# One reduction over 19 lanes for VectorE's adds and folds, and three of seven pair chunks split into rounded part and rest by GpSimd

**Profiler page.** The page is one execution under the profiler, slowest core; times in us unless marked ns, Lnnn a source line. Parts: engine busy times, 40 slices in busy tenths (PEclk is TensorE's granted clock), DMA queues, the critical chain, the costliest instruction groups (busy, mean ns, idle before and its releaser), DMA issues.

```text
span 653.7 us, 13225 instructions
## 1 busy us (share of the span) xinstructions
PE 640.2 (98%) x2641; PEld 485.2 (74%) x2641; DVE 556.1 (85%) x1400; ACT 542.6 (83%) x1893; POOL 380.1 (58%) x341
## 2 busy tenths in 40 slices
PE   6889999999999999999999999999999999999998
PEld 6567777777777777777777777777777777786673
DVE  1687998989889889898998988989889889898982
ACT  4178898998989989899898898998989989898851
POOL 6765575666655666656767565666655656333530
PEclk9889999999999999999999999999999999999999
DMA  6172033021130221303202123032130220201100
GB/s 228 23 209 91 12 93 100 13 92 42 61 98 12 91 71 34 97 11 91 88 18 96 28 74 99 12 91 52 51 98 11 91 87 18 95 4 63 71 1 0
DMA packets 29801, 42.75 MB, mean 65 GB/s; under 512 B 16772, under 2 KB 25468, under 8 KB 27313
## 3 DMA queue, kind: packets, MB, share of 16 engines
q1 hardware_dynamic: 24019, 41.18, 19.7%
q0 software_dynamic: 5632, 1.35, 2.4%
q10 hardware_dynamic: 130, 0.00, 0.0%
HBM read 39.23 MB, written 1.91 MB: 63 GB/s over the span
## 4 chain that ended last, share of the span: by engine, by line
PE 90%; DVE 3%; ACT 2%; DMA 2%; issue 2%; POOL 1%; SPq 0%; DVEq 0%; ACTq 0%
PE y_ps L775 21%; PE y_ps L776 21%; PE y_ps L777 21%; PE x_ps L761 14%; PE s_ps L785 5%; ACT prod L506 1%; PE y_ps L864 1%; POOL gathered L446 1%; DMA x_shifted<-x_scratch 1%; PE y_ps L866 1%; PE y_ps L865 1%; PE y_ps L882 1%; DVE acc_v L643 1%; PE y_ps L810 1%; PE y_ps L871 1%
## 5 line engine op out<-in xcount | busy, mean ns | idle before, releaser
L506 ACT ACTIVATE prod<-y_ps,x_rows 128x128 f32<-128x128 f32 x1216 | 339.2, 397 | 44.5 <-PE y_ps L777 37.4
L775 PE MATMUL y_ps<-w_hi,x_hi 128*128 128x512 f32 (+1 forms) x640 | 308.8, 483 | 1.8 <-ACT x_hi L479 1.2
L421 POOL TENSOR_TENSOR acc_g<-acc_g,prod 128x512 f32<-128x512 f32 x128 | 172.9, 1351 | 175.5 <-ACT prod L506 174.2
L776 PE MATMUL y_ps<-w_lo,x_hi 128*128 128x512 f32 (+1 forms) x640 | 249.9, 390 | 0.0
L777 PE MATMUL y_ps<-w_hi,x_lo 128*128 128x512 f32 (+1 forms) x640 | 249.3, 390 | 0.0
L636 DVE SCALAR_TENSOR_TENSOR acc_v<-y_ps,x_rows,acc_v 128x128 f32<-128x128 f32 x768 | 215.4, 342 | 5.2 <-PE y_ps L777 2.8
L411 POOL DMA_INDIRECT gathered<-in_table,rows_now x168 | 179.5, 1068 | 54.1 <-issue 31.7
L643 DVE TENSOR_TENSOR acc_v<-acc_v,prod 128x512 f32<-128x512 f32 (+1 forms) x192 | 135.6, 706 | 53.8 <-ACT prod L506 53.2
L775 PEld LDWEIGHTS y_ps<-w_hi,x_hi 128*128 128x128 f32 x640 | 120.6, 188 | 45.8 <-ACT x_hi L479 1.8
L776 PEld LDWEIGHTS y_ps<-w_lo,x_hi 128*128 128x128 f32 x640 | 121.0, 189 | 40.6 <-issue 0.3
L777 PEld LDWEIGHTS y_ps<-w_hi,x_lo 128*128 128x128 f32 x640 | 120.4, 188 | 25.7
(11 more groups left out here) (80 smaller groups left out, 285.6 us busy)
## 6 DMA issues: line engine op xcount, KB each, us to landing
x_shifted<-x_scratch SPq DMA_DIRECT2D x20, 1228.5 KB
x_rep<-x_scratch SPq DMA_DIRECT2D x21, 175.5 KB
x_diag<-x_rows SPq DMA_DIRECT2D x176, 7.5 KB
gathered<-in_table,rows_now POOLq DMA_INDIRECT x168
S<-in_w SPq DMA_DIRECT2D x6, 416.0 KB, 7.7
w_raw<-in_w SPq DMA_DIRECT2D x1, 1344.0 KB, 7.2
x_scratch<-gathered SPq DMA_DIRECT2D x21, 58.5 KB
wt_sb<-in_wt SPq DMA_DIRECT2D x1, 768.0 KB
```

Source lines behind the costliest of these rows:

```text
L421: nc.gpsimd.tensor_tensor(acc_g[:, tp, 0:width], acc_g[:, tp, 0:width], prod[:, SLOT[c], 0:width], ALU.add).then_inc(g_op, 1)
L506: last = nc.scalar.activation(into[:, i * CROSS:(i + 1) * CROSS], y_bank(c)[:, i * CROSS:(i + 1) * CROSS], ACT.Copy, scale=x0_rows[:, par, ...
L775: mm(y, hi, w1_hi[:, w], start=True, stop=False)
L776: mm(y, hi, w1_lo[:, w], start=False, stop=False)
```

**Starting point.**

- median of three runs: 654.56 us
- the profiled execution: 655.51 us
- its span: 653.7 us
- TensorE busy: 640.2 us (98%)
- VectorE busy: 556.1 us (85%)
- ScalarE busy: 542.6 us (83%)
- GpSimd busy: 380.1 us (58%)
- the chain that ended last, share of TensorE: 90%

**Computes.**

```python
e = jnp.stack([tbl_0[ids[:, 0]], ..., tbl_38[ids[:, 38]]], axis=1)  # 512 x 39 x 16
# three cross layers, each 128 wide; x0 = xk = e at the start
for W in [f0, f1, f2]:
    z = jnp.einsum('bfd,bgd->bfgd', x0, xk).reshape(b, f * g, d)
    cur = jnp.einsum('bpd,pm->bmd', z, W)
    outs.append(cur)
    xk = cur
z = jnp.sum(jnp.concatenate(outs, axis=1), axis=-1)                # 512 x 384
h = jnp.concatenate([z, dense_ctx], axis=1)
h = jnp.maximum(h @ W_top1 + b_top1, 0.0)
h = jnp.maximum(h @ W_top2 + b_top2, 0.0)
y = h @ W_top3
```

**Patch.** VectorE's two kinds of adds, its merge and its two folds go. ScalarE writes the products of chunks 0, 1, 3, 6 and 9 into 19 lanes of 128 columns (chunks 4 and 7 into `prod` as before), VectorE's three chunks and GpSimd's two add onto some of these lanes in place, and one reduction sums all 19 to `x2`. GpSimd splits the pair chunks 0, 2 and 4 of steps 1 to 21 into rounded part and rest, and TensorE sums these chunks with three `f32r` matmuls in place of one of f32. The places of the pair products and their matmuls among the chunks move. The copies of row numbers go from GpSimd to VectorE, the split of the context's weights goes from ScalarE and VectorE to GpSimd ahead of the end of the loop, and the second dense weight is loaded when layer 2 is done, into a freed tile.

```diff
-KIND = [INIT_V, INIT_G, MULT_V, ADD_V, ADD_G, MULT_V, ADD_V, ADD_G, MULT_V, ADD_V]
+KIND = [LANE, LANE, MULT_V, LANE, ADD_G, MULT_V, LANE, ADD_G, MULT_V, LANE]
+ONTO = {2: 0, 5: 3, 8: 6, 4: 1, 7: 1}
...
-AT_MULTIPLY = [2, 3, 5, 8, 11, 14, 17]
-AT_SUM = [7, 10, 13, 16, 19, 22, 25]
+SPLIT = [0, 2, 4]
+SPLIT_BUFS = 2
+SPLIT_AT = [(0,), (2,), (4,), (), (), ()]
+AT_ROWS_TAKEN = 10
+AT_MULTIPLY = [1, 2, 3, 8, 11, 14, 16]
+AT_SUM = [9, 10, 14, 15, 19, 20, 25]
...
-AT_FOLD, AT_X2 = 2, 3
+AT_X2 = 1
...
 (GpSimd)
+            def split_pairs(s, c):
...
+                gp.wait_ge(pairs_ready, s * PAIR_CHUNKS + c + 1)
...
+                nc.gpsimd.tensor_copy(hi, both).then_inc(pairs_hi_ready, 1)
+                gp.wait_ge(pairs_hi_ready, splits_to(s, c))
+                nc.gpsimd.tensor_tensor(pairs_lo[:, k % SPLIT_BUFS, 0:width], both, hi,
+                                        ALU.subtract).then_inc(pairs_lo_ready, 1)
...
 (VectorE)
             def accumulate(s, par, t, c):
...
-                else:
-                    dve.wait_ge(prod_ready, n * PRODUCTS + PRODUCTS_TO[c])
-                    lanes = slice(0, chunk_fields(c) * CROSS)
-                    dve.wait_ge(v_op, n * V_OPS + steps_on(chunk_fields(c) - 1, c))
-                    nc.vector.tensor_tensor(acc_v[:, tp, lanes], acc_v[:, tp, lanes],
-                                            prod[:, SLOT[c], lanes], ALU.add).then_inc(v_op, 1)
-            def merge(n, tp):
...
-                nc.vector.tensor_tensor(acc_v[:, tp, :], acc_v[:, tp, :], acc_g[:, tp, :],
-                                        ALU.add).then_inc(folded, 1)
-            def fold(n, tp):
...
+            def make_x2(n, tp):
                 dve.wait_ge(v_op, (n + 1) * V_OPS)
                 dve.wait_ge(g_op, (n + 1) * G_OPS)
+                dve.wait_ge(prod_ready, (n + 1) * PRODUCTS)
                 wait(dve, s_made, n - 1)
-                nc.vector.tensor_tensor(x2[:, tp, :], acc_v[:, tp, 0:CROSS],
-                                        acc_v[:, tp, CROSS:2 * CROSS], ALU.add).then_inc(x2_ready, 1)
+                nc.vector.tensor_reduce(
+                    x2[:, tp, :], lanes[:, tp, :].rearrange("p (l m) -> p m l", m=CROSS),
+                    axis=AX.X, op=ALU.add).then_inc(x2_ready, 1)
...
 (TensorE, sum_pairs)
-                pe.wait_ge(pairs_ready, i + 1)
-                mm(out, w0[0:rows, w], pairs[0:rows, buf, 0:width], start=first,
-                   stop=final).then_inc(pairs_used, 1)
+                if c in SPLIT and not (isinstance(s, int) and s == 0):
+                    k = SPLIT.index(c)
+                    pe.wait_ge(pairs_lo_ready, splits_to(s, c))
...
+                    mm(out, w0_hi[0:rows, k, :], hi, start=first, stop=False)
+                    mm(out, w0_lo[0:rows, k, :], hi, start=False, stop=False)
+                    mm(out, w0_hi[0:rows, k, :], lo, start=False, stop=final).then_inc(pairs_used, 1)
+                else:
+                    pe.wait_ge(pairs_ready, i + 1)
+                    mm(out, w0[0:rows, w], pairs[0:rows, buf, 0:width], start=first,
+                       stop=final).then_inc(pairs_used, 1)
```

More of the change, by code:

```diff
@@ L56 @@
 W2_FIELDS = 3
-MLP_LOADS = 12
+MLP_LOADS = 11
 W2_WHOLE = 6
@@ L60 @@
 W2_LOADS = [W2_WHOLE // W2_FIELDS, 6, FIELDS // W2_FIELDS]
-INIT_V, INIT_G, MULT_V, ADD_V, ADD_G = range(5)
-KIND = [INIT_V, INIT_G, MULT_V, ADD_V, ADD_G, MULT_V, ADD_V, ADD_G, MULT_V, ADD_V]
-SLOT = {c: i for i, c in enumerate(c for c in range(Y_CHUNKS) if KIND[c] in (ADD_V, ADD_G))}
+LANE, MULT_V, ADD_G = range(3)
+KIND = [LANE, LANE, MULT_V, LANE, ADD_G, MULT_V, LANE, ADD_G, MULT_V, LANE]
+ONTO = {2: 0, 5: 3, 8: 6, 4: 1, 7: 1}
+SLOT = {c: i for i, c in enumerate(c for c in range(Y_CHUNKS) if KIND[c] == ADD_G)}
 def chunk_fields(c):
     return min(YF, FIELDS - c * YF)
+FIRST_LANE = {c: sum(chunk_fields(i) for i in range(c) if KIND[i] == LANE)
+              for c in range(Y_CHUNKS) if KIND[c] == LANE}
+LANES = sum(chunk_fields(c) for c in FIRST_LANE)
 PRODUCTS = sum(k != MULT_V for k in KIND)
 PRODUCTS_TO = [sum(k != MULT_V for k in KIND[:c + 1]) for c in range(Y_CHUNKS)]
-V_STEPS = [chunk_fields(c) if KIND[c] == MULT_V else 1 if KIND[c] == ADD_V else 0
-           for c in range(Y_CHUNKS)]
+V_STEPS = [chunk_fields(c) if KIND[c] == MULT_V else 0 for c in range(Y_CHUNKS)]
 V_OPS_TO = [sum(V_STEPS[:c + 1]) for c in range(Y_CHUNKS)]
@@ L131, in program @@
         pairs = sb("pairs", [GF, PAIR_BUFS, GROUPS * P], f32)
+        w0_hi = sb("w0_hi", [GF, len(SPLIT), CROSS], f32r)
+        w0_lo = sb("w0_lo", [GF, len(SPLIT), CROSS], f32r)
+        pairs_hi = sb("pairs_hi", [GF, SPLIT_BUFS, GROUPS * P], f32r)
+        pairs_lo = sb("pairs_lo", [GF, SPLIT_BUFS, GROUPS * P], f32r)
         w1_hi = sb("w1_hi", [P, FIELDS * CROSS], f32r)
@@ L157, in program @@
         x0_diag = sb("x0_diag", [P, 2, GROUPS, SPT * FCOLS], f32)
+        wt2_sb = x0_diag[:, :, :, :].rearrange("p i t w -> p (i t w)")[
+            :, 0:HIDDEN1 // P * HIDDEN2].rearrange("p (k m) -> p k m", m=HIDDEN2)
         x1_hi = sb("x1_hi", [P, 2, GROUPS * P], f32r)
@@ L160, in program @@
         prod = sb("prod", [P, len(SLOT), YF * CROSS], f32)
-        acc_v = sb("acc_v", [P, 2, YF * CROSS], f32)
-        acc_g = sb("acc_g", [P, 2, YF * CROSS], f32)
+        lanes = sb("lanes", [P, 2, LANES * CROSS], f32)
         x2 = sb("x2", [P, 2, CROSS], f32)
@@ L165, in program @@
         r2 = sb("r2", [P, BATCH], f32)
+        wt1_context_raw = r2[0:3 * CONTEXT, :]
         with ExitStack() as until_rounded:
@@ L186, in program @@
         s_hi = sb("s_hi", [P, S_BUFS, BATCH], f32r)
-        h1 = prod[:, 0:HIDDEN1 // P, :]
-        h2 = acc_v
+        lanes_flat = lanes[:, :, :].rearrange("p i w -> p (i w)")
+        h1 = lanes_flat[:, 0:HIDDEN1 // P * BATCH].rearrange("p (m b) -> p m b", b=BATCH)
+        h2 = lanes_flat[:, HIDDEN1 // P * BATCH:(HIDDEN1 + HIDDEN2) // P * BATCH].rearrange(
+            "p (m b) -> p m b", b=BATCH)
         y_sb = r2[0:1, :]
@@ L225, in program @@
         w0_ready = sem("w0_ready")
+        w0_hi_ready, w0_lo_ready = sem("w0_hi_ready"), sem("w0_lo_ready")
+        pairs_hi_ready, pairs_lo_ready = sem("pairs_hi_ready"), sem("pairs_lo_ready")
         w1_hi_ready = sem("w1_hi_ready")
@@ L262, in pair_rows, with splits_to, lanes_of @@
             return GF
+        def splits_to(s, c):
+            return (s - 1) * len(SPLIT) + SPLIT.index(c) + 1
+        def lanes_of(tp, c, width=YF * CROSS):
+            begin = FIRST_LANE[ONTO.get(c, c)] * CROSS
+            return lanes[:, tp, begin:begin + width]
         def wait(engine, semaphore, value):
@@ L314, in load_later @@
             def load_later():
-                for dst, src in ((wt1_sb[:, :, :], wt1), (wt2_sb[:, :, :], wt2),
-                                 (wt3_sb[:, :], wt3), (bt1_sb[:, :], bt1), (bt2_sb[:, :], bt2),
+                for dst, src in ((wt1_sb[:, :, :], wt1), (wt3_sb[:, :], wt3), (bt1_sb[:, :], bt1), (bt2_sb[:, :], bt2),
                                  (w2_whole[:, :], w2[:, 0:W2_WHOLE * CROSS])):
@@ L386, in _ @@
                 sp.dma_start(w2_raw[:, cols], w2[:, cols]).then_inc(w2_loaded[i], 16)
+            sp.wait_ge(s_made, TILES)
+            sp.dma_start(wt2_sb, wt2).then_inc(wt2_loaded, 16)
             sp.wait_ge(y_ready, 1)
@@ L392, in _ @@
         def _(gp):
[L393 to L398, removed]
             def gather(s, par, pair, which):
@@ L414, in gather, with split_context @@
                     ).then_inc(gather_done[par], 16)
+            def split_context():
+                gp.wait_ge(mlp_loaded, MLP_LOADS * 16)
+                nc.gpsimd.tensor_copy(wt1_context_parts[:, :],
+                                      wt1_context_raw[:, :]).then_inc(context_rounded, 1)
+                nc.gpsimd.tensor_copy(dense_parts[:, :], dense_raw[:, :]).then_inc(context_rounded, 1)
+                gp.wait_ge(context_rounded, 2)
+                lo = slice(0, CONTEXT)
+                nc.gpsimd.tensor_tensor(wt1_context_parts[lo, :], wt1_context_raw[lo, :],
+                                        wt1_context_parts[lo, :],
+                                        ALU.subtract).then_inc(context_ready, 1)
+                gp.wait_ge(context_ready, 1)
+                lo = slice(2 * CONTEXT, 3 * CONTEXT)
+                nc.gpsimd.tensor_tensor(dense_parts[lo, :], dense_raw[lo, :], dense_parts[lo, :],
+                                        ALU.subtract).then_inc(context_ready, 1)
+                gp.wait_ge(context_ready, 2)
             def add(s, par, t, c):
@@ L420, in add @@
                 wait(gp, g_op, n * G_OPS + G_OPS_TO[c] - 1)
-                nc.gpsimd.tensor_tensor(acc_g[:, tp, 0:width], acc_g[:, tp, 0:width],
+                into = lanes_of(tp, c, width)
+                nc.gpsimd.tensor_tensor(into, into,
                                         prod[:, SLOT[c], 0:width], ALU.add).then_inc(g_op, 1)
+            def split_pairs(s, c):
```

(107 more changed lines are left out.)

42 lines of the change are left out of this document (5 added, 37 removed).

**Estimate beforehand.** TensorE was taken to bound the loop, busy for 519.46 of 520 us. From 654.6 us, 7.3 us less pair-chunk work, 2 us of new waits and 0.5 us less at the end gave about 649 us, range 644 to 656 us.

**After the run.** Change in run time: +22.3%.

The changed kernel takes 801.2 us (median of four runs, 799.97 to 802.01) where the kernel before takes 653.92 us: 1.223 times as long, with a 95% interval of 1.219 to 1.228. The profiled execution has a span of 798.7 us, 145.0 us more than the 653.7 us of before.

What follows compares the result with a forecast made beforehand.

Steps and rivals of the forecast that it cites:

- the reduction's length: VectorE's one sum over 2,432 lane columns per tile: estimated at 2.3 to 3.2 us, 2.6 us likeliest.
- The chain: In a step's first tile, reduction, pair product and chunk 2's multiplies delay chunk 7's bank: 0.1 us each, 2 us.
- the other tiles have time: In tiles behind a step's first, pair matmuls ahead of chunk 7 give it time; no loss counted there.
- The rival: GpSimd's split delays reduction and VectorE's products: 0.2 us in each of 64 tiles, 13 us, near 660 us; slower: chance 0.15.
- the 7.3 us: TensorE's saving from three rounded matmuls per pair chunk: 0.12 us for each of 60 chunks in steps 1 to 20.
- what VectorE is spared: VectorE's relieved work in the loop: worth nothing by itself, since only TensorE's work or new waits change the loop's length.

**Why the prediction was wrong.**

The prediction was 649 us, 1% faster, with a range of 644 to 656 us; 801.2 us was measured.

**The main cause.** The one sum over 19 lanes takes 4.49 us per tile, since its consecutive elements stand 512 bytes apart in SBUF. It stands ahead of VectorE's products of layer 2's chunk 2, whose PSUM bank TensorE needs for chunk 7, and TensorE waits 109 us in all for such products. With the lanes stored so that a sum's elements stand 8 bytes apart, and nothing else changed but the writers' addresses, the reduction took 2.69 us and the kernel 696.7 us; with only 11 of the lanes read (eight left out of the sum), 2.69 us as well and 699.3 us. So some 102 to 104 us of the 147 us lost are the reduction's length, which its layout makes.

**The step that failed first: the reduction's length.** The prediction put 2.6 us (2.3 to 3.2) on it, worked out from additions of two packed runs of 384 and 512 columns. Measured behind the end of the kernel, with all other engines idle, the same 2,432 elements take 2.69 us side by side and 4.22 us at 512 bytes, and in the loop 4.49 us. The estimate was right for packed data and was carried over to a pattern that no row of before showed: the only reduction in that trace reads its elements side by side.

**The chain was right, its sum was not.** Reduction, pair product, chunk 2's four products, chunk 7: that is the order in which the trace of the changed kernel shows TensorE stopped, 2.24 us in a step's first tile. The prediction gave it 0.1 us per first tile, 2 us in all, though its own times had the bank free up to 0.5 us late (307.9 against 307.36). Even with a reduction of 2.69 us and no split at all, 0.64 us were measured in nearly every step, 13.2 us in all, in a kernel of 672.6 us. The reduction there begins only when GpSimd's add of chunk 7 has ended, not when ScalarE's last product is there, as the prediction had it.

**That the other tiles have time did not hold.** The pair matmuls ahead of chunk 7 were to give the tiles behind a step's first slack; in the changed kernel the second tile waits 2.18 us at chunk 7, and 0.57 us at its first chunk. VectorE is busy for 591 of the loop's 640 us and has little room to catch up from tile to tile. At a reduction of 2.69 us it depends on the split: with it the second tile still loses 0.58 and 0.44 us, without it only the first tile waits.

**The rival was right in kind and too small.** The prediction's way to a slower end was the split by GpSimd, holding up VectorE's products and the reduction, at 0.2 us per tile and 660 us. The split does cost: without it the kernel takes 765.9 us, 35 us less (27 us less where only 11 lanes are summed). VectorE is busy for 53 us less there: pair products take 0.73 us in place of 0.98, and copies of row numbers, which the prediction did not price, 0.16 us in place of 1.24. The reduction's waits for GpSimd are hardly the split's doing, for they are 27.6 us with it and 22.1 us without. A rival for the reduction's own length was not priced at all.

**What held.** A pair chunk in three rounded matmuls starts a matmul every 0.17 us, 0.52 us in all, where 0.53 us was forecast; no run shows by itself the 7.3 us that this was to save. The prediction called what VectorE is spared worth nothing by itself; in fact VectorE was spared nothing, for 287 us of reduction stand where some 224 us of adds, merge and folds stood.

**Behind some waits the clock is lower.** In the changed kernel, behind one wait of 2.18 us the granted clock was 0.50 for a stretch of 3.4 us, and TensorE's matmuls followed each other every 0.43 us in place of 0.23; around another of 2.24 us it stayed full. With only 11 lanes summed the mean clock is 0.995 instead of 0.964, and TensorE's busy time 24.5 us less for the same matmuls (676.6 to 652.1).

**What stays open.** With neither the long reduction nor the split (11 lanes summed and no pair chunk split, 672.6 us), 18 us of loss remain: TensorE is idle for 11.0 us more than before the change (24.5 against 13.5 us), mostly the waits for VectorE's products (13.2 us), and busy for 6.6 us more, which was not told apart. With the reduction moved behind chunk 2's products the kernel took 742.7 us, 58 us less than the changed kernel; what the place alone is worth stays open, as pair products and row copies became shorter too, and this share overlaps with that of the length.

**What to carry to other kernels.**

Price a sum by the pattern in which it reads, not by its number of elements: if the trace has no row of that pattern, give the length a range that reaches well above the packed one (1.7 times here, 4.49 against 2.69 us), and ask what then comes late. When a buffer is freed by an engine that is off the critical path, write down everything that this engine does ahead of freeing it; a long instruction there can put the engine on the critical path (here 2.2 us of wait at a time behind a reduction of 4.49 us). Where many lanes are summed at the end, store them so that the elements of one sum lie close together, here 8 bytes apart; writing them so lengthened ScalarE's products by some 0.01 to 0.02 us and left the other writers' times as they were.

**What the runs showed of the hardware.**

- VectorE's reduction reads f32 elements 8 bytes apart as fast as packed ones (2.69 us for 2,432), and elements 16, 32 or 512 bytes apart at 1.7 to 2.0 ns each in place of 1.1. From 11 to 19 lanes, 1,024 elements more, the packed sum grows by 1.07 us (1.04 ns each) and the one at 512 bytes by 1.71 us (1.67 ns each).
- The spread reduction is 6 to 7% longer in the loop than by itself (4.49 against 4.22 us with 19 lanes, 2.69 against 2.51 us with 11); the reduction at 8 bytes is as long in the loop as by itself (2.69 us). What lengthens the spread one beside the other engines' work was not tried.
- VectorE's copy of 8 columns of row numbers takes 1.24 us in the changed kernel's loop and 0.16 us where GpSimd splits nothing. Pair products, which read two tensors in SBUF, take 0.98 us on average while GpSimd splits, adds and gathers, and 0.73 us where it splits nothing. The Trainium skill says in "SBUF — State Buffer", section "Who interferes with whom", that a VectorE instruction with two SBUF inputs contends with a GpSimd instruction that reads SBUF; the trace agrees, with 0.54 us for a pair product beside an idle GpSimd and 2.88 us for two beside its split and add. The split as such does not decide it: with the reduction moved behind chunk 2 and the split kept, the averages were 0.73 us for pair products and 0.23 us for the copies.
